# The last tile of the last batch of a two-layer attention kernel gets a program of its own

## What was changed

The last tile of the last batch leaves the ordinary program on all four compute engines. The other tiles keep theirs (the branches on `cur` in `head` go, since `head` is no longer called after the last batch). In the last tile the third piece of scores comes ahead of the product of tile 5; the maximum is taken for 12 heads and then for 4; exponentials, reciprocals, normalisations and transposes go by quarters of four heads, each transposed quarter into a bank of its own and the sum into another bank; and the layer norm's end is two VectorE passes with the power on GpSimd between them.

```diff
+LAST = NB - 1
+QUARTERS = [(q * HEADS // 4, (q + 1) * HEADS // 4) for q in range(4)]
+END_FILLS = [(0, 2), (2, 4), (4, 7), (7, 10)]
+END_MAX = [(0, 12), (12, 16)]
+        end_hi, end_lo = (t[:, 0:CH * P // D, :].rearrange("p i (k n) -> p (i k) n", n=P) for t in (x1T_hi, x1T_lo))
+        END_BANK, END_OUT = [S_BANK[0], S_BANK[1], S_BANK[2], E_BANK], X_BANK
@@ stores @@
-            for s in (4, 5, 6, 7):
+            for s in (4, 5, 6):
                 store(NB - 1, s)
+            sp.wait_ge(end_final, 1)
+            sp.dma_start(out_v[:, NB * TILES - 1:NB * TILES, :].rearrange("p t n -> p (t n)"),
+                         y[:, (TILES - 1) % YSLOTS, :]).then_inc(out_stored[(TILES - 1) % YSLOTS], 16)
@@ tensor @@
+            def end_pT(q):
+                pe.wait_ge(end_probs_ready, q + 1)
+                if q == 0:
+                    pe.wait_ge(s_biased, 3 * NB * TILES)
+                c0, c1 = END_FILLS[q]
+                for c in range(c0, c1):
+                    ins = nc.tensor.transpose(END_BANK[q][:, (c - c0) * P:(c - c0 + 1) * P],
+                                              f_slot(TILES - 1, c * P, (c + 1) * P), ident[:, :])
+                ins.then_inc(end_filled, 1)
+
+            def end_pv(q):
+                pe.wait_ge(end_lo_ready, q + 1)
+                for c in range(*END_FILLS[q]):
+                    ins = three_pass(END_OUT[:, 0:D], end_hi[:, c, :], end_lo[:, c, :], vo_hi[:, c, :], vo_lo[:, c, :], c == 0, c == CH - 1)
+                if q == 3:
+                    ins.then_inc(out_filled, 1)
+
+            def last_tile(b):
+                s = TILES - 1
+                pT(b, s - 2, 0)
+                scores(b, s, 0, False)
+                pT(b, s - 2, 1)
+                scores(b, s, 1, False)
+                pT(b, s - 2, 2)
+                scores(b, s, 2, False)
+                pv(b, s - 2, 0)
+                pT(b, s - 1, 0)
+                pv(b, s - 2, 1)
+                pv(b, s - 2, 2)
+                pT(b, s - 1, 1)
+                pv(b, s - 1, 0)
+                pT(b, s - 1, 2)
+                end_pT(0)
+                pv(b, s - 1, 1)
+                pv(b, s - 1, 2)
+                end_pT(1)
+                end_pv(0)
+                end_pT(2)
+                end_pv(1)
+                end_pT(3)
+                end_pv(2)
+                end_pv(3)
@@ scalar @@
+            def end_exp(q):
+                act.wait_ge(end_max_ready, sum(h1 <= QUARTERS[q][0] for _, h1 in END_MAX) + 1)
+                for h in range(*QUARTERS[q]):
+                    e = f_slot(TILES - 1, h * KEYS, (h + 1) * KEYS)
+                    j = (TILES - 1) % 2
+                    ins = nc.scalar.activation(e, e, ACT.Exp, bias=negmax[:, j, h:h + 1], accum_out=sums[:, j, h:h + 1])
+                ins.then_inc(end_exp_done, 1)
+
+            def end_split(q):
+                c0, c1 = END_FILLS[q]
+                act.wait_ge(end_filled, q + 1)
+                copy(end_hi[:, c0:c1, :].rearrange("p c n -> p (c n)"), END_BANK[q][:, 0:(c1 - c0) * P]).then_inc(end_hi_ready, 1)
+
+            def end(b):
+                end_exp(0)
+                end_exp(1)
+                pT_split(b, 6, 1)
+                pT_split(b, 6, 2)
+                end_exp(2)
+                end_exp(3)
+                act.wait_ge(end_hi_ready, 2)
+                end_split(2)
+                ln_norm(b, 5)
+                end_split(3)
+                ln_norm(b, 6)
@@ vector @@
+            def end_max(i):
+                h0, h1 = END_MAX[i]
+                dve.wait_ge(s_biased, 3 * (NB * TILES - 1) + (2 if i == 0 else 3))
+                v.tensor_reduce(negmax[:, (TILES - 1) % 2, h0:h1],
+                                f_slot(TILES - 1, h0 * KEYS, h1 * KEYS).rearrange("p (h n) -> p h n", n=KEYS), AX.X, ALU.max,
+                                negate=True).then_inc(end_max_ready, 1)
+
+            def end_recip(q):
+                h0, h1 = QUARTERS[q]
+                dve.wait_ge(end_exp_done, q + 1)
+                v.reciprocal(rsum[:, (TILES - 1) % 2, h0:h1], sums[:, (TILES - 1) % 2, h0:h1]).then_inc(end_rsum_ready, 1)
+
+            def end_copy(q):
+                c0, c1 = END_FILLS[q]
+                dve.wait_ge(end_filled, q + 1)
+                v.tensor_copy(end_hi[:, c0:c1, :].rearrange("p c n -> p (c n)"), END_BANK[q][:, 0:(c1 - c0) * P]).then_inc(end_hi_ready, 1)
+
+            def end_split(q):
+                c0, c1 = END_FILLS[q]
+                dve.wait_ge(end_hi_ready, q + 1)
+                v.tensor_tensor(end_lo[:, c0:c1, :].rearrange("p c n -> p (c n)"), END_BANK[q][:, 0:(c1 - c0) * P],
+                                end_hi[:, c0:c1, :].rearrange("p c n -> p (c n)"), ALU.subtract).then_inc(end_lo_ready, 1)
+
+            def end_norm():
+                t, j = NB * TILES - 1, (TILES - 1) % YSLOTS
+                yt = y[:, j, :]
+                dve.wait_ge(out_stored[j], 16 * (TILES // YSLOTS) * LAST + 16 * ((TILES - 1) // YSLOTS))
+                dve.wait_ge(out_filled, t + 1)
+                v.tensor_tensor(yt, END_OUT[:, 0:D], xrow[:, (TILES - 1) * D:TILES * D], ALU.add).then_inc(y_summed, 1)
+                dve.wait_ge(y_summed, t + 1)
+                v.bn_stats(stats[:, :], yt).then_inc(y_stats, 1)
+                dve.wait_ge(y_stats, t + 1)
+                v.bn_aggr(meanvar[:, j, :], stats[:, :]).then_inc(y_meanvar, 1)
+                dve.wait_ge(y_meanvar, t + 1)
+                v.tensor_scalar(var_eps[:, j:j + 1], meanvar[:, j, 1:2], EPS, None, ALU.add).then_inc(var_ready, 1)
+                v.scalar_tensor_tensor(out=yt, in0=yt, scalar=meanvar[:, j, 0:1], in1=ln_gb[:, 0, :],
+                                       op0=ALU.subtract, op1=ALU.mult).then_inc(end_centred, 1)
+                dve.wait_ge(end_centred, 1)
+                dve.wait_ge(rstd_chain, t + 1)
+                v.scalar_tensor_tensor(out=yt, in0=yt, scalar=rstd[:, j:j + 1], in1=ln_gb[:, 1, :],
+                                       op0=ALU.mult, op1=ALU.add).then_inc(end_final, 1)
+
+            def last_tile(b):
+                s = TILES - 1
+                pT_split(b, s - 2, 0)
+                s_bias(b, s, 0)
+                pT_split(b, s - 2, 1)
+                s_bias(b, s, 1)
+                pT_split(b, s - 2, 2)
+                recip(b, s - 1, 0)
+                end_max(0)
+                s_bias(b, s, 2)
+                end_max(1)
+                pT_copy(b, s - 1, 0)
+                recip(b, s - 1, 1)
+                pT_split(b, s - 1, 0)
+                end_recip(0)
+                ln_stats(b, s - 2, False)
+                end_recip(1)
+                pT_split(b, s - 1, 1)
+                pT_split(b, s - 1, 2)
+                end_copy(0)
+                end_split(0)
+                end_recip(2)
+                end_copy(1)
+                end_split(1)
+                end_recip(3)
+                end_split(2)
+                ln_stats(b, s - 1, False)
+                end_split(3)
+                end_norm()
@@ gpsimd @@
+            def end_normalise(q):
+                h0, h1 = QUARTERS[q]
+                pool.wait_ge(end_rsum_ready, q + 1)
+                p = f_slot(TILES - 1, h0 * KEYS, h1 * KEYS).rearrange("p (h n) -> p h n", n=KEYS)
+                g_.tensor_tensor(p, p, rsum[:, (TILES - 1) % 2, h0:h1].unsqueeze(2).broadcast_to([P, h1 - h0, KEYS]),
+                                 ALU.mult).then_inc(end_probs_ready, 1)
+
+            def end_rstd():
+                t, j = NB * TILES - 1, (TILES - 1) % YSLOTS
+                pool.wait_ge(var_ready, t + 1)
+                g_.tensor_tensor(rstd[:, j:j + 1], var_eps[:, j:j + 1], small[:, 1:2], ALU.pow).then_inc(rstd_chain, 1)
+
+            def last_tile(b):
+                s = TILES - 1
+                rstd_of(b, s - 3)
+                normalise(b, s - 1, 0)
+                ln_affine(b, s - 3)
+                normalise(b, s - 1, 1)
+                end_normalise(0)
+                rstd_of(b, s - 2)
+                end_normalise(1)
+                end_normalise(2)
+                end_normalise(3)
+                rstd_of(b, s - 1)
+                ln_affine(b, s - 2)
+                ln_affine(b, s - 1)
+                end_rstd()
@@ in batch of each compute engine, and at its end @@
+                    if b == LAST and s == TILES - 1:
+                        last_tile(b)
+                        continue
...
-            batch(0, False)
-            for b in range(1, NB):
-                batch(b, True)
-            head(NB, True, False)
+            for b in range(NB):
+                batch(b, b > 0)
```

More of the change, by code:

```diff
@@ L202, in build @@
         rstd_ready, rstd_chain, y_scaled, y_final = (sem(n) for n in ("rstd_ready", "rstd_chain", "y_scaled", "y_final"))
+        end_max_ready, end_exp_done, end_rsum_ready, end_probs_ready = (sem(n) for n in (
+            "end_max_ready", "end_exp_done", "end_rsum_ready", "end_probs_ready"))
```

(133 more changed lines are left out.)

5 lines of the change are left out of this document (removed).

## The program it belongs to

```
# L1: q = output of L0, k = v = ctx; bias = graph_attn_bias = fside
scores = jnp.einsum('bhqd,bhkd->bhqk', qh / np.sqrt(dk), kh)
scores = scores + bias + graph_attn_bias
weights = jax.nn.softmax(scores, axis=-1)
ctx = jnp.einsum('bhqk,bhkd->bhqd', weights, vh)
out = ctx.reshape(B, Lq, H * dv) @ wo + bo + residual
mu = jnp.mean(out, axis=-1, keepdims=True)
var = jnp.var(out, axis=-1, keepdims=True)
out = (out - mu) * jax.lax.rsqrt(var + LN_EPS) * ln_g + ln_b
```

## The kernel as it stood

| what | value |
|---|---|
| median of 3 runs | 404.01 us (403.5 to 404.98) |
| the profiled execution, its own time | 404.73 us |
| its span in the trace | 402.9 us |
| TensorE matmul busy | 383.6 us (95%) |
| ScalarE (ACT) busy | 313.7 us (78%) |
| VectorE (DVE) busy | 294.7 us (73%) |
| GpSimd (POOL) busy | 289.7 us (72%) |
| granted TensorE clock, mean | 0.99 |

### One profiled run, no edit

One profiled execution on the slowest core, in us unless ns is written; L12 is line 12 of the kernel. 1 busy time (PEld: TensorE's weight loads), 2 busy tenths in 40 slices (PEclk: granted clock), 3 DMA queues, 4 the chain that ended last, 5 costly groups with the idle time before them and its releaser, 6 DMA issues.

```text
span 402.9 us, 8209 instructions
## 1 busy us (share of the span) xinstructions
PE 383.6 (95%) x2688; PEld 355.4 (88%) x2688; DVE 294.7 (73%) x643; ACT 313.7 (78%) x1367; POOL 289.7 (72%) x285
## 2 busy tenths in 40 slices
PE   6999999999999999999999999999999999999973
PEld 5686979999999989999999889999999899999872
DVE  5573778787777687868886777778787687877852
ACT  2365666999988658998979569999978579999861
POOL 8185168679965896688955895789847975799654
PEclk9999999999999999999999999999999999999987
DMA  6982991116450170236340351253530502122000
GB/s 201 398 279 75 339 271 61 63 66 151 139 194 13 54 258 13 64 113 167 128 154 2 92 219 33 107 123 93 167 115 2 202 16 64 63 84 83 15 26 28
DMA packets 29580, 47.71 MB, mean 118 GB/s; under 512 B 10465, under 2 KB 22626, under 8 KB 29538
## 3 DMA queue, kind: packets, MB, share of 16 engines
q1 hardware_dynamic: 28816, 46.45, 35.7%
q10 hardware_dynamic: 722, 0.74, 0.5%
HBM read 40.44 MB, written 6.74 MB: 117 GB/s over the span
## 4 chain that ended last, share of the span: by engine, by line
PE 73%; ACT 10%; DVE 7%; DMA 3%; POOL 3%; SPq 2%; issue 1%; POOLq 0%; DVEq 0%
PE bank L338 21%; PE bank L339 20%; PE bank L340 20%; PE bank L502 8%; DMA fs<-in_wv 3%; ACT attn L671 2%; ACT fs L702 2%; ACT g_hi L652 2%; PE bank L448 1%; PE bank L366 1%; POOL xrow L1099 1%; ACT pt_hi L691 1%; POOL fs L1085 1%; PE bank L402 1%; DVE stats L959 1%
## 5 line engine op out<-in xcount | busy, mean ns | idle before, releaser
L702 ACT ACTIVATE fs<-fs,negmax 128x77 f32<-128x77 f32 x512 | 179.2, 357 | 16.8 <-DVE negmax L927 12.3
L1085 POOL TENSOR_TENSOR fs<-fs,rsum 128x616 f32<-128x616 f32 x64 | 78.0, 1219 | 57.2 <-DVE rsum L938 57.2
L702 ACT ACTIVATION_READ_ACCUMULATOR fs<-fs,negmax 128x1 f32 x512 | 100.2, 196 | 0.0
L338 PE MATMUL bank<-vo_hi,pt_hi 128*128 128x256 f32 x320 | 93.2, 291 | 0.0
L1079 POOL TENSOR_TENSOR fs<-fs,rb 128x1232 f32<-128x1232 f32 x32 | 91.0, 2851 | 0.0
L339 PE MATMUL bank<-vo_lo,pt_hi 128*128 128x256 f32 x320 | 90.2, 282 | 0.0
L340 PE MATMUL bank<-vo_hi,pt_lo 128*128 128x256 f32 x320 | 90.0, 281 | 0.0
L922 DVE SCALAR_TENSOR_TENSOR fs<-fs,bank 128x462 f32<-128x462 f32 (+1 forms) x96 | 55.5, 579 | 31.7 <-PE bank L340 29.5
L338 PE MATMUL bank<-g_hi,x1T_hi 128*128 128x462 f32 (+1 forms) x192 | 71.8, 374 | 0.0
L339 PE MATMUL bank<-g_lo,x1T_hi 128*128 128x462 f32 (+1 forms) x192 | 67.1, 349 | 0.0
L340 PE MATMUL bank<-g_hi,x1T_lo 128*128 128x462 f32 (+1 forms) x192 | 66.9, 348 | 0.0
(11 more groups left out here) (146 smaller groups left out, 726.3 us busy)
## 6 DMA issues: line engine op xcount, KB each, us to landing
fs<-in_fside SPq DMA_DIRECT2D x32, 616.0 KB, 4.1
xT_sb<-in_xT SPq DMA_DIRECT2D x4, 1024.0 KB, 6.9
out<-work SPq DMA_DIRECT2D x32, 128.0 KB, 1.8
rb<-rb_rows SPq DMA_DIRECT2D x4, 616.0 KB, 5.1
xrow<-in_x SPq DMA_DIRECT2D x4, 512.0 KB, 5.4
xrow<-in_x SPq DMA_DIRECT2D x4, 384.0 KB, 3.2
blk_v_hi<-vh_parts SPq DMA_DIRECT2D x8, 154.0 KB, 4.7
blk_v_lo<-vh_parts SPq DMA_DIRECT2D x8, 154.0 KB, 4.9
```

The lines of the kernel that those rows point to most:

```text
L338: mm(dst, a_hi, b_hi, start=start, stop=False)
L702: ins = nc.scalar.activation(e, e, ACT.Exp, bias=negmax[:, s % 2, h:h + 1], accum_out=sums[:, s % 2, h:h + 1])
L1085: g_.tensor_tensor(p, p, rsum[:, s % 2, h0:h1].unsqueeze(2).broadcast_to([P, h1 - h0, KEYS]), ALU.mult).then_inc(probs_ready, 1)
```

## A guess before measuring

TensorE bounds the whole span, but the change acts on the last tile's serial tail: savings of 1.9, 3.3 and 0 to 0.3 us, summed to 5.3, less 1, gave 399.7 us, 8 times in 10 between 398.2 and 401.8.

## Timing with the edit

Faster: a run takes 0.85% less time than it did.

The changed kernel takes 400.33 us (median of 4 runs, 399.74 to 400.9), the kernel before 404.06 (median of 4, 403.5 to 404.98): the medians differ by 3.7 us or 0.9%. The ratio on record, which is not simply that of the medians, is 0.9915, 95% interval 0.9893 to 0.9937. The profiled executions took 399.74 us (span 397.9) and 404.73 us (span 402.9).

What follows compares the result with a forecast made beforehand.

Steps and rivals of the forecast that it cites:

- The end of the layer norm saves 1.9 us: Last tile's layer norm, 4.55 us before: only the chain to the power, one VectorE pass and a hop stay, saving 1.9 us.
- strongest way to the other side: Last tile: VectorE holds tile 5's sum, 60 matmuls at half clock cost 4.8 us, GpSimd's wait 1.4: 404.9 us; slower 0.02.
- Behind the exponentials 7.6 us become 4.3: Last tile, end of exponentials to sum: with quarters, three are through before the last exponential is, saving 3.3 us.
- The exponentials start 0.5 us earlier and end 0 to 0.3 us earlier: Last tile's exponentials: start at 381.0 instead of 381.50 us, but the end gains only 0 to 0.3 us.
- behind a product, so they end at about the old time: ScalarE evacuates two transposes of the tile before between the last tile's exponentials, leaving a gain of 0 to 0.3 us.
- 1 us off, because the granted clock can fall: Tail of the last tile: 1 us deducted from the saving, because TensorE still has holes and its granted clock can fall.

## Review

### Why the prediction was right, and where it was right by luck

The prediction said 399.7 us, faster; 400.33 was measured. Times below are from traces, compared by their tail: from the start of a ScalarE copy just ahead of all that was changed to the end. The change shortened it by 4.55 us. **The main cause of the gain is that less of the last tile's work stands in series at its end.** The last run of matmuls of its output product, up to the sum, holds 9 of them in place of all 30 and takes 1.44 us in place of 3.95, and the layer norm, which now ends with one VectorE pass after the power (the variance's inverse root, on GpSimd), takes 3.21 in place of 4.55. The remaining 0.7 us is that the run starts earlier.

Undoing each part in the changed kernel bears this out. With all 30 matmuls held until the last low part was made, and TensorE kept at least as busy meanwhile with the same matmuls into a spare bank, at a granted clock of 1.00, the tail was 2.0 us longer (402.43 us). With the ordinary layer norm end put back alone it was 1.7 us longer (401.71 us).

The clock comes in by the start of that run. Filling TensorE's holes in the kernel before with 16 matmuls, and nothing else, took 1.5 us off its tail: the clock stayed at 1.00 and the run of 30 started 1.5 us earlier, but was nearly as long (3.86 us). The parts overlap (1.7 + 2.0 + 1.5 is more than 4.55): against that filled kernel the change gains 3.0 us, 2.4 by the shorter run and 1.3 by the layer norm, less 0.8 because its last run starts later.

Point by point:

- *The end of the layer norm saves 1.9 us.* The mechanism was right, the size too large: 4.55 us became 3.21, a saving of 1.3. The prediction's strongest way to the other side had the reason in it, that the last power waits on GpSimd behind passes for the tile before (put there at 1.4 us, measured 0.6), but the sum did not count it. The variance was ready at 393.81 us and the power began at 394.40, behind four passes for tiles 5 and 6. In the kernel whose product was held back those passes were over, and the same layer norm took 2.69 us, 1.86 less than 4.55: the prediction's figure, for a GpSimd that is free. With the ordinary end put back in the changed kernel the same wait made it 4.94 us, so at equal queues the new end is worth 1.7.
- *Behind the exponentials 7.6 us become 4.3.* They became 5.0. The last quarter's low part did wait for tile 6's layer norm, as counted, but 0.54 us where 0.8 were put: its input was copied by 389.94 us, it began at 390.48. What was too small are the steps around it: from the last normalisation to the copy 0.64 us (388.82 to 389.46) where the transposes were put at 0.35, and from the first of the nine matmuls to the sum 1.44 (391.08 to 392.52) where they were put at 1.1.
- *The exponentials start 0.5 us earlier and end 0 to 0.3 us earlier.* They started 0.65 and ended 0.5 earlier, counted from the same upstream instruction. The step that failed is "behind a product, so they end at about the old time". The halt of ScalarE for tile 6's transposes was there, 0.71 us, but it moved with the rest: with the old order of scores and the undivided maximum put back, the exponentials began 0.66 later and the traced end came 0.86 later (one trace; the median time, 400.43 us, does not tell it from the changed kernel). The maximum sits on VectorE's queue in front of tile 6's last reciprocal, and delays that tile's transposes too.
- *1 us off, because the granted clock can fall.* This deduction was wrong, and its sign was the other way. The clock of the changed tail was 1.00 from 380 to 392 us; the fall was a cost of the kernel before (0.57 between 384 and 388 us, in both of its traces) that the changed tail does not show. TensorE was busy for 2.70 of the 4 us ahead of that fall, and for 3.79 of them in the changed kernel. The Trainium skill says of this clock, in "TensorE: Matmul & The Clock Gate", Part 1, that "the default state is throttled, and activity releases the throttle". The trace agrees in kind: 16 matmuls into an unused bank were enough to keep it at 1.00.

So the traced gain of 4.55 us against a predicted 4.3 is two terms that were 1.2 us too large, one that was at least 0.2 too small, and a deduction of 1 us that was not due. The mechanism of the two large terms was right; that the total came so near is luck, since these errors cancel. The gain by the medians, 3.7 us, is smaller than that of the two traces: runs of one kernel differ by 1 to 2 us and more in parts that the change does not touch, and the clock does not fall in every run of the kernel before.

What is left open: how often the kernel before loses its clock outside the two traces (in 5 of 48 other runs a mean clock of 0.997 or 0.998 leaves no room for the fall; with the holes filled the ratio was 0.9983, interval 0.9957 to 1.0009, so the times alone do not confirm the 1.5 us), and what quarters are worth by themselves. With reciprocals and normalisation by halves the kernel took 401.15 us and its traced tail was 2.0 us longer, but some 0.7 of this came from six matmuls that this edit left in front of the last transposes, and by the median times the difference is 0.8. Banks of their own for the transposed quarters were not undone by any run; in the kernel before, the last transposes waited 0.97 us for a shared one.

### What to carry to other kernels

At the end of a kernel, where nothing is left to overlap with, count what stands in series behind the last unavoidable step, and pull forward what doesn't need it: here a sum in one bank was started on three of its four quarters (21 of 30 matmuls), while the fourth was still being made. Then look at the queues of the helpers, for once the main path is short the end is set by leftovers: after this change the chain that ended last ran through GpSimd's passes for the two tiles before, so that by this trace a faster product alone would have gained nothing more. And when the setup of a kernel varies by more than the effect, measure from an instruction just upstream of the change.

### What the runs showed of the hardware

- The same VectorE pass took 0.48 or 1.00 us. The centring pass (two inputs in SBUF, 128x256) started at 393.73 us, just after a GpSimd pass of 0.72 us had begun at 393.72, and took 1.00. In the kernel whose product was held back GpSimd was idle when this pass began (397.80), and it took 0.48, as did the last pass of the same form. The other way round, GpSimd's power of 128 elements took 0.73 us beside a centring pass and 0.55 alone. The Trainium skill, "SBUF — State Buffer", section "SBUF: two separate sides", calls the port pair that VectorE and GpSimd share "an exclusive lock, not a bandwidth split", held for the whole instruction by whichever starts first; this includes a VectorE operation with two SBUF inputs against a GpSimd one that reads SBUF. These numbers agree in kind: the pass ended 0.29 us after GpSimd's record did. They do not settle that the block is complete, for a pass of 0.48 us held until that record's end at 394.44 would have ended at 394.92, and it ended at 394.73.
- A hole does not by itself lower the granted clock. With the old order of scores put back, TensorE waited 1.17 us at one go ahead of 382.52, was busy for 2.83 us between 380 and 384, and the clock stayed at 1.00 from 384 to 392. In the kernel before it waited 0.88 us (ahead of 382.93) and then 0.93 (ahead of 384.51), was busy for 2.70 us between 380 and 384, and from 384 to 388 the clock was 0.57.
